# The last tile's y in a two-block FFN kernel: one half rounded on VectorE, both turned halves taken from PSUM in the plain form

**Profiler page.** How to read it: one execution, slowest core, us unless ns; L and a number is a source line. 1 busy time by engine, 2 the same in 40 slices (tenths; PEclk the granted TensorE clock), 3 DMA queues, 4 the chain that set the end, 5 groups by cost and what they waited for, 6 DMA issues and landing times. The chain is left out here.

```text
span 1028.1 us, 19417 instructions
## 1 busy us (share of the span) xinstructions
PE 924.9 (90%) x5788; PEld 549.2 (53%) x5886; DVE 919.9 (89%) x965; ACT 928.1 (90%) x1073; POOL 431.9 (42%) x814
## 2 busy tenths in 40 slices
PE   1557699999999999999999999999999999998994
PEld 0434455555555555555555555555555555555562
DVE  2988889999999999999999999999999999999874
ACT  6888879999999999999999999999999999999752
POOL 0023344444445545544454545545544453443310
PEclk9977899999999999999999999999999999999997
DMA  9791000100111111101001111111101010000000
GB/s 358 257 400 33 24 11 23 34 23 24 35 34 34 33 33 33 33 23 32 32 13 33 33 33 33 33 33 33 33 22 32 14 46 23 22 23 24 11 11 21
DMA packets 32495, 52.33 MB, mean 51 GB/s; under 512 B 12228, under 2 KB 12484, under 8 KB 31044
## 3 DMA queue, kind: packets, MB, share of 16 engines
q1 hardware_dynamic: 32452, 51.79, 14.7%
HBM read 43.39 MB, written 8.39 MB: 50 GB/s over the span
## 5 line engine op out<-in xcount | busy, mean ns | idle before, releaser
L1926 PE MATMUL pB<-gate_up_t,xq_t 128*128 128x512 bf16 x993 | 235.2, 379 | 2.3 <-ACT arena L999 0.5
L1926 PEld LDWEIGHTS pB<-gate_up_t,xq_t 128*128 128x128 bf16 x1024 | 98.7, 98 | 114.2 <-ACT arena L999 0.9
L1926 PE MATMUL pB<-w_t,xq_t 128*128 128x512 bf16 x505 | 132.9, 386 | 17.5 <-ACT arena L990 10.9
L1914 PE MATMUL pB<-ident,arena 128*128 128x128 f16 (+1 forms) x1520 | 132.5, 239 | 12.5 <-ACT arena L1025 9.5
L1914 PEld LDWEIGHTS pB<-ident,arena 128*128 128x128 f16 (+1 forms) x1520 | 120.7, 113 | 33.0 <-ACT arena L1025 11.1
L1979 PE MATMUL pB<-had,arena 128*128 128x128 f32 x1024 | 133.4, 278 | 1.2 <-ACT arena L999 0.7
L1979 PEld LDWEIGHTS pB<-had,arena 128*128 128x128 f32 x1024 | 125.1, 192 | 14.7 <-ACT arena L990 5.0
L1991 PE MATMUL pB<-down_t,arena 128*128 128x512 bf16 x481 | 125.6, 385 | 2.2 <-issue 0.8
L1991 PE MATMUL pB<-w_t,hq_t 128*128 128x512 bf16 x483 | 120.1, 380 | 4.1 <-ACT hq_t L968 1.4
L1389 DVE TENSOR_TENSOR arena<-arena 128x1024 f32<-128x1024 f32 x96 | 117.3, 1222 | 3.6 <-PE pB L1914 0.8
L1390 DVE TENSOR_TENSOR arena<-arena 128x1024 f32<-128x1024 f32 x96 | 116.7, 1216 | 0.0
(11 more groups left out here) (129 smaller groups left out, 1848.7 us busy)
## 6 DMA issues: line engine op xcount, KB each, us to landing
x<-in_x_dram SPq DMA_DIRECT2D x32, 256.0 KB, 2.7
xb<-in_x_dram SPq DMA_DIRECT2D x32, 256.0 KB, 2.6
out_dram<-arena SPq DMA_DIRECT2D x32, 256.0 KB, 2.0
gate_up_t<-in_L_ffn_w_dram SPq DMA_DIRECT2D x4, 1024.0 KB, 8.8
arena<-in_L_ffn_w_dram SPq DMA_DIRECT2D x4, 1024.0 KB, 13.2
arena<-in_L_ffn_w_gate_dram SPq DMA_DIRECT2D x4, 1024.0 KB, 19.4
arena<-in_L_ffn_w_up_dram SPq DMA_DIRECT2D x4, 1024.0 KB, 8.0
arena<-in_L_ffn_w_down_dram SPq DMA_DIRECT2D x4, 1024.0 KB, 10.0
```

The source lines that it names most:

```text
L1914: last = nc.tensor.transpose(dst[:, b * P:(b + 1) * P], src[:, (first + b) * P:(first + b + 1) * P], eye[:, :])
L1926: last = nc.tensor.matmul(dst[:, :], x_t[:, k, :], w_t[:, k, n * D:(n + 1) * D], start=(k == 0), stop=(k == KD - 1))
```

**Timings so far.**

| what | before |
|---|---|
| device time, median of 3 runs | 1031.92 us (1031.52 to 1032.08) |
| profiled execution: its time | 1029.96 us |
| profiled execution: its span | 1028.1 us |
| TensorE matmul busy | 924.9 us (90%) |
| VectorE busy | 919.9 us (89%) |
| ScalarE busy | 928.1 us (90%) |
| GpSimd busy | 431.9 us (42%) |
| granted TensorE clock, mean | 0.977 |

**Task.**

```python
def act_quant(x, bits=ACT_BITS):
    qb = float(2 ** (bits - 1))
    scale = qb / jnp.clip(jnp.max(jnp.abs(x), axis=-1, keepdims=True), EPS)
    xq = jnp.clip(jnp.round(x * scale), -qb, qb - 1) / scale
    return x + jax.lax.stop_gradient(xq - x)
...
def h_bitlinear(x, w):
    return jnp.einsum('bsh,oh->bso', act_quant(fwht(x)), weight_quant(w))
...
gate = bitlinear(x, w_gate)
up = bitlinear(x, w_up)
intermediate = jax.nn.silu(gate) * up
return h_bitlinear(intermediate, w_down)
...
x = x + _L0_ffn_ref(_L0_cond_ref(x, itok_B_0_7, L0_cond_weights, fside_8xS_0), L0_ffn_w1, ...)
x = x + _L1_ffn_ref(_L1_cond_ref(x, itok_B_1_198, L1_cond_weights), L1_ffn_w_gate, L1_ffn_w_up, L1_ffn_w_down)
```

**Change tried.** For tile 31 alone, which lies in the unrolled ending, VectorE rounds columns 0 to 1023 of y and ScalarE columns 1024 to 2047; the turn of the first half waits for VectorE's half, that of the second half for ScalarE's. VectorE takes both turned halves from PSUM as min(value - 1536, 127), which gives the integers themselves, here with the sign that `chain_out` turns by its -1.0. The product with the column sums falls away for this tile, and the first of the 16 matmuls opens the accumulation. The other 31 tiles keep their form.

```diff
+        def is_final(u, tile):
+            return isinstance(u, int) and tile == TILES - 1
...
-                    nc.gpsimd.tensor_scalar(c("dd", par), c("ymx", par), wcol[:, DOWN, 3:4], 1.0, ALU.mult, ALU.mult)\
+                    nc.gpsimd.tensor_scalar(c("dd", par), c("ymx", par), wcol[:, DOWN, 3:4],
+                                            -1.0 if is_final(u, tile) else 1.0, ALU.mult, ALU.mult)\
                         .then_inc(chain_y, 1)
...
             def round_y(u, tile):
                 act.wait_ge(chain_y, done(u, tile, 4, 3))
-                nc.scalar.activation(fly1, fly1, ACT.Copy, scale=c("yq", tile % 2), bias=MAGIC_LOW)\
+                part = fly1[:, INNER // 2:] if is_final(u, tile) else fly1
+                nc.scalar.activation(part, part, ACT.Copy, scale=c("yq", tile % 2), bias=MAGIC_LOW)\
                     .then_inc(yr_ready, 1)
...
                 round_y(0, 31)
-                take_y(0, 31, 0)
-                take_y(0, 31, 1)
...
+            def round_last():
+                dve.wait_ge(chain_y, done(0, TILES - 1, 4, 3))
+                part = fly1[:, :INNER // 2]
+                nc.vector.tensor_scalar(part, part, c("yq", (TILES - 1) % 2), MAGIC_LOW, ALU.mult, ALU.add)\
+                    .then_inc(last_half_rounded, 1)
+
+            def take_last(n):
+                dve.wait_ge(ht1_done, done(0, TILES - 1, 2, n + 1))
+                dve.wait_ge(ffn1_done, done(0, TILES - 2, 4, 2 * n + 2))
+                nc.vector.tensor_scalar(hq1_t[:, 8 * n:8 * n + 8, :].rearrange("p k t -> p (k t)"),
+                                        bank("y", n)[:, :].bitcast(F16), HALF, 127.0, ALU.subtract, ALU.min)\
+                    .then_inc(hq1_ready, 1)
...
                 residual2(0, 30)
+                round_last()
+                take_last(0)
+                take_last(1)
                 residual2(0, 31)
...
             def turn_y(u, tile, n):
-                pe.wait_ge(yr_ready, done(u, tile, 1))
+                if n == 0 and is_final(u, tile):
+                    pe.wait_ge(last_half_rounded, 1)
+                else:
+                    pe.wait_ge(yr_ready, done(u, tile, 1))
...
-                    nc.tensor.matmul(bank("down")[:, :], sum_factors[:, :], sum_rows[:, :], start=True, stop=False)
-                partial(bank("down"), hq1_t, down_t, n, ffn1_done)
+                    if not is_final(u, tile):
+                        nc.tensor.matmul(bank("down")[:, :], sum_factors[:, :], sum_rows[:, :], start=True, stop=False)
+                partial(bank("down"), hq1_t, down_t, n, ffn1_done, is_final(u, tile))
```

More of the change, by code:

```diff
@@ L276, in adaln_ffn_kernel @@
         sums_made = sem("sums_made")
+        last_half_rounded = sem("last_half_rounded")
         cond0_done = sem("cond0_done")
@@ L1986, in turn_h, with partial @@
                 turn(bank("h", n)[:, :].bitcast(F16), low(hid_of(u, tile)), 8 * n, 8, ident_16, ht0_done)
-            def partial(dst, x_t, w_t, n, product_sem):
+            def partial(dst, x_t, w_t, n, product_sem, starts=True):
                 for k in range(4 * n, 4 * n + 4):
                     last = nc.tensor.matmul(dst[:, :], x_t[:, k, :], w_t[:, k, :],
-                                            start=(k == 0 and w_t is not down_t), stop=(k == KI - 1))
+                                            start=(k == 0 and starts), stop=(k == KI - 1))
                 last.then_inc(product_sem, 1)
```

**Effect.** Change in run time: -0.28%.

| what | before | after |
|---|---|---|
| device time, median of 9 runs each | 1032.07 us (1030.09 to 1033.17) | 1028.93 us (1027.04 to 1030.47) |
| ratio | | 0.9972 (95% interval 0.9961 to 0.9982) |
| profiled execution: time, span | 1029.96, 1028.1 us | 1027.04, 1025.2 us |
| matmuls recorded on TensorE | 5788 | 5787 |

The ratio makes the change faster by 0.28%, about 2.9 us, with an interval of 1.9 to 4.0 us; the two medians differ by 3.1. Single runs of one kernel lie 3 us apart, as far as the two medians do, so a single pair of runs does not rank them. A point that both traces share helps: the third small column of tile 31, the scale for which the rounding waits.

What follows compares the result with a forecast made beforehand. It took the last 14 us, one tile with nothing overlapping, as the place to gain: 1.26, 0.44 and 0.58 us start the matmuls 2.28 us earlier, 1.77 kept after the clock; 1030.2 us, range 1029.3 to 1031.2.

Steps and rivals of the forecast that it cites:

- The three terms of the chain: Last tile, up to the 16 matmuls: rounding starts turns 1.26 us earlier, take saves 0.44, column-sum product's 0.58 goes.
- the half rounding on VectorE: Last tile's rounding: half a row takes about 0.75 us against 1.28 for 2048 columns; first turn starts 1.26 us earlier.
- the take: Last tile, after the first eight turns: VectorE takes a turned half in 0.68 us instead of 1.12, saving 0.44.
- the column-sum product's 0.58 us: Last tile, just before the 16 matmuls: the product with the column sums falls away, saving its 0.58 us.
- the first matmul 2.28 us earlier: Last tile's down product: the 16 matmuls start 2.28 us earlier, near 1016.96, from the three shortened steps together.
- ScalarE's half would not count: Last tile's rounding: ScalarE's half ends while TensorE still turns the first half, so it adds nothing to the chain.
- The step that failed: the clock: Last 16 matmuls: rise keeps its distance from the first turn, 11.4 matmuls run slowly instead of 9.1, gain 1.77 us.
- three places for the rise: TensorE's clock near the end: rise stays at 1023.29 (gain 1.14), follows the first turn (1.77) or the matmuls' start (2.28).
- The slower case of the forecast: Loop, 90% busy on three engines: new instructions shift programs in memory, losing 0.2% or more, about 1033 us; chance 0.04.
- the forecast gain: End of the kernel: last matmul ends near 1023.06 instead of 1024.83, 1.77 us gained.

**Why the kernel became faster, and by more than was forecast.**

**The main cause.** The last tile's chain of steps, on which nothing overlaps, became 2.25 us shorter. From GpSimd's third small column of that tile, the scale for which the rounding waits, to the first matmul of its down product it took 5.27 us before and 3.02 after, and both numbers came out the same in a second profiled execution of each kernel. With only the rounding split the way was 1.25 us shorter, with only the plain takes and no column sums 1.01 us, and the two add up. With TensorE held at full clock by extra matmuls in both kernels, so that the clock has no say, the change still shortened the way from the column to the end of the matmuls from 8.22 to 6.22 us, and the medians differed by 2.34 us (1029.46 and 1027.12).

**The three terms of the chain: right in size.** The forecast had the half rounding on VectorE at 0.75 us, estimated from a full row's 1.28; it took 0.752. It had the take at 0.68; it took 0.692. It had the column-sum product's 0.58 us gone, and it is. It had the first matmul 2.28 us earlier; it came 2.25 us earlier. Some luck is in the last agreement: the forecast put the take on the chain, while in the changed kernel the chain runs through all 16 turns, and the take ended 0.13 us before they did. The two ways were nearly equally long. That ScalarE's half would not count held too: it lasted 1.15 us and ended while the first eight turns were under way.

The Trainium skill, page "VectorE: DVE Perf Modes", section "The perf-mode tier table", has an operation of one tensor with scalars (tensor_scalar), as this rounding is, run at twice the rate of a two-tensor operation on 32-bit data in SBUF. The trace agrees: 1.28 us for 2048 columns in the tensor_scalar form, and 1.22 us for 1024 columns in the two-tensor form.

**The step that failed: the clock.** The forecast took the one rise that the trace of the kernel before shows, 6.96 us after the first turn, as a fixed distance. From that it had the rise near 1022.03, the 16 matmuls at 6.10 us, and only 1.77 of the 2.28 us left at the end. The rise came at 1019.73, 4.76 us after the first turn, and the matmuls took 5.02 us: instead of taking 0.51 us back, the clock added 0.57 to the chain's 2.25. Measured from the third column to the end of the matmuls the two pairs of executions gave 2.82 and 3.11 us, close to the measured 2.9 (1.9 to 4.0).

The distance is no constant: it was 6.96 and 7.87 us in two executions of the kernel before, 4.76 and 5.06 in two of the changed one, 8.29 with the rounding split alone, and 3.35 with the plain takes alone. Nor is an earlier restart enough for an earlier rise: with the turns 1.11 us after the third column (the rounding split, alone or in the whole change) the distance was 4.76, 5.06 and 8.29 us.

Why it differs between kernels is not shown, but it does not look like chance alone. In the three executions in which TensorE waited 0.44 us for ScalarE's take between the turns and the column-sum product, it stayed at half clock for 13.64 to 13.66 us. In the three with the takes on VectorE, where the turns ran straight on into the matmuls, it was 10.25 and 10.23 us (the changed kernel) and 6.84 (plain takes alone). So the plain takes may bring the rise forward by removing that wait. The forecast gave the wait no say in the clock, and no run tested it by itself.

The Trainium skill, page "TensorE: Matmul & The Clock Gate", section "Part 1: The HAM clock gate", says that the monitor that gates the clock runs freely and is not reset when a kernel starts, so that the same kernel shows a different number of slow matmuls from run to run. The two executions of each kernel agree: the same 16 matmuls took 5.59 and 6.04 us in the kernel before, and 5.02 and 5.17 in the changed one. By that rule the place of the rise in one profile is one sample. What moved between two executions of a kernel was the fall: 2.09 and 2.99 us after the end of tile 30's product in the kernel before, 2.04 and 2.37 us in the changed one, while the time at half clock stayed the same to 0.02 us.

**The range was too narrow for what was known.** The forecast named three places for the rise, with 1.14, 1.77 and 2.28 us of gain. None of them gave a gain above 2.28, and the range ended at 1029.3, some 2.6 us below the time before, though nothing in one trace excluded a rise that comes sooner after the first turn than it had there.

**What stays open.** How much of the 2.9 us is the clock on average is not settled. In the profiled pairs it added 0.57 and 0.87 us, but six executions are too few when the 16 matmuls range from 4.32 to 6.25 us, and the interval of the timed gain holds the 2.25 of the chain alone. The timed gain with only the plain takes, 2.0 us (1.1 to 2.9) where the chain became 1.01 us shorter, suggests that the takes also gain something through the clock, and does not prove it. The slower case of the forecast, that the loop loses from shifted programs, did not show: the third column came at 1013.97 and 1015.09 us in two executions of the kernel before, and at 1013.86 and 1016.75 in two of the changed one. With two of each, a shift smaller than this spread can't be excluded. The sum of that case was also off: a loss of 0.2% is 2.06 us, which gives 1034.0 us by itself and 1032.2 with the forecast gain taken off, and not about 1033.

**What to carry to other kernels.**

Where a kernel ends in a chain with nothing to overlap, every step of it counts in full: give an idle engine half of a wide step, and use the shortest form of each, even where that form would cost too much in the loop. Sum such a chain from the rows, but where TensorE's clock changes in it, do not carry the one rise of a trace over: take the sum at either level as bounds, and look whether the change adds or removes waits of TensorE on the way. To read a gain of 0.3% when runs of a kernel lie 3 us apart, measure in the traces from a point that both kernels share and that lies just ahead of the change.

**What the runs showed of the hardware.**

- The granted clock of TensorE, once it had fallen to half in the rest of 7.5 to 8.8 us ahead of the last tile, rose between 3.35 and 8.29 us after TensorE's work began again. Two executions of one and the same kernel differed by 0.91 us (6.96 and 7.87), in another kernel by 0.30 (4.76 and 5.06). From its fall to its rise it was 13.65 and 13.66 us in the two executions of the first kernel and 10.25 and 10.23 in those of the second.
- The rest is what lets it fall. With 38 extra matmuls in the rest the granted clock stayed at 1.00, the 16 matmuls took 3.57 instead of 5.59 or 6.04 us, and the kernel before became 0.23% faster (ratio 0.9977, 0.9968 to 0.9986) by work that computes nothing. In the changed kernel the median was 1027.12 us with 32 of them and 1028.93 without, in two different sets of runs.
- Before the change's point, executions of unchanged work reached the same column between 1013.86 and 1016.75 us, a spread of 2.9 us, as large as the whole gain.
